# Cross attention's softmax sums: from VectorE's reduction to ScalarE's accumulator output, in a two-layer attention kernel on one core

## The chip, the core and the metric

The kernel runs on one NeuronCore of a Trainium2 chip. A core has a matrix engine (PE; its weight loads are a row of their own, PEld), VectorE (DVE), ScalarE (ACT), GpSimd (POOL) and SyncE (SP, which issues the transfers). Each engine works through its own instruction list in order and waits on semaphores for the others. The metric is the device time of one execution in microseconds, lower is better.

## The reference

Input is x (4 batches, 1024 rows, 256 columns) and a context of 77 rows for each batch. Layer 0 is pre-norm: causal, block-masked self attention (16 heads of 16 columns), cross attention to the context, and a feed-forward of 1024. Layer 1 is cross attention to the same context with 16 heads of 64, then a layer norm. All arithmetic of the reference is float32. The part that the change touches is the softmax of the two cross attentions:

```python
scores = jnp.einsum('bhqd,bhkd->bhqk', q, k) / jnp.sqrt(jnp.float32(Dh))
p = jax.nn.softmax(scores, axis=-1)
out = jnp.einsum('bhqk,bhkd->bhqd', p, v).transpose(0, 2, 1, 3).reshape(B, S, D)
```

For each row of x that is, per cross attention, 16 heads with 77 scores each: the maximum is taken, the exponentials are formed and summed, and each is divided by its head's sum.

## The kernel before

Work is cut into batches (b, 4), tiles of 128 rows (t, 8 in a batch), and for self attention windows (4 heads of 512 rows). The first 90 us or so build tables from the context. Then four batches follow each other, and the self attention of one batch is interleaved with the cross attentions and the feed-forward of the batch before it.

The names in the order lists stand for steps. In self attention, MAX is the matrix product whose result VectorE reduces to row maxima (line 1411), S is the score product that ScalarE evicts from PSUM through the exponential (line 1272), and VAL multiplies with the values (line 1127). PSUM has eight banks; five of them form one ring that nearly all matrix products share, so a product can only start when an earlier one's bank has been drained.

A cross attention of one tile (function `cross` gives its steps; k is 0 for layer 0 and 1 for layer 1) goes so. SC: four score products of 4 heads x 77 columns, each into a bank. MX (line 1439): VectorE takes the maxima of a bank, one reduction for 4 heads. EX (line 1310): ScalarE forms exponentials, four instructions for a bank, one for each head since the maximum enters as a bias that differs by head. NM (lines 1448 and 1449): after two banks, thus for 8 heads, VectorE sums 616 columns by head and takes the reciprocals; GpSimd then multiplies the 616 columns (line 1033). PT (line 1174 on PE, 1318 on ScalarE): the probabilities are transposed in three pieces. The product with the values ends it. There are 64 such cross attentions, so 256 banks, 1024 EX instructions and 128 NM steps.

The order of each engine's list comes from a planner in the kernel (`program_orders`). It holds a table of steps with a planned duration and what they come after (`program_ops`), and at each turn takes the step with the least planned start plus EAGER times its due time (`group_due`, from PERIOD and the other constants). Its planned durations decide only the order; on the chip each step starts when its engine has reached it and its semaphores have come. The banks of the ring are given out in the same run of the planner.

Of the kernel before, what the change touches and what calls it, by code (L numbers as in the profile page):

```python
# [28 lines left out]
ACT = mybir.ActivationFunctionType  # L29
AX = mybir.AxisListType  # L30
# [4 lines left out]
M = 77  # L35
# [71 lines left out]
def program_ops():  # L107
# [4 lines left out]
    def op(eng, name, b, t, i, us, *after, lat=0.0):  # L112
        ops[eng, name, b, t, i] = (us, lat, after)
# [4 lines left out]
    def tile(eng, name, b, t, i=0):  # L118

        return (eng, name, b + t // TT, t % TT, i)  # L120
# [14 lines left out]
    def cross(k, b, t, query, us):  # L135
        for c in range(BANKS):
            op("pe", "SC" + k, b, t, c, us, query, *([("sp", "LK0", b, 0, 0)] if k == "0" else [("sp", "LA1", b, 0, 0)]))
            op("dve", "MX" + k, b, t, c, 0.5, ("pe", "SC" + k, b, t, c), tile("act", "EX" + k, b, t - 1, c))
            op("act", "EX" + k, b, t, c, 1.05, ("dve", "MX" + k, b, t, c), ("act", "EX" + k, b, t, c - 1),
               *[tile("pe", "PT" + k, b, t - 1, x) for x in range(3)])  # L140
        for i in range(2):
            op("dve", "NM" + k, b, t, i, 1.1, ("act", "EX" + k, b, t, 2 * i + 1), tile("pool", "NM" + k, b, t - 1, i))
            op("pool", "NM" + k, b, t, i, 1.3, ("dve", "NM" + k, b, t, i))
        for i in range(3):
            op("pe", "PT" + k, b, t, i, 0.45 if i < 2 else 0.23, ("pool", "NM" + k, b, t, min(i, 1)))
            op("act", "PT" + k, b, t, i, 0.55 if i < 2 else 0.35, ("pe", "PT" + k, b, t, i))
        packed = each("act", "PT" + k, b, t, 3)
        if k == "0":
            op("pe", "PV0", b, t, 0, 11 * P * F + 0.05, *packed, ("sp", "LV0", b, 0, 0))
            op("act", "PV0", b, t, 0, 0.35, ("pe", "PV0", b, t, 0), tile("pe", "CO0", b, t - 1))  # L150
            op("pe", "CO0", b, t, 0, 2 * D * F, ("act", "PV0", b, t, 0))
            op("pool", "BO0", b, t, 0, 0.8, ("dve", "NSAO", b, t, 0))
            norm("CO0", b, t, [tile("pe", "LT3", b, t - 1)], ("pe", "CO0", b, t, 0), ("pool", "BO0", b, t, 0))
        else:
            op("pe", "CO1", b, t, 0, NCH * D * F + 0.05, *packed, ("sp", "LVW", b, 0, 0))
            norm("CO1", b, t, [], ("pe", "CO1", b, t, 0))
# [120 lines left out]
    return {k: (us, lat, [a for a in after if a in ops]) for k, (us, lat, after) in ops.items()}  # L277


PERIOD, FIRST, STRETCH, EAGER = 381.8092, 66.9176, 2.0, 0.0015  # L280
SELF_HALF, SELF_FIRST, SELF_STEP, MAX_AHEAD = 30.4166, 273.9245, 26.5733, 60.0
CTX_FIRST, CTX_STEP, CTX_LATE = -1.1993, 26.6827, 11.6763
PRE_NORM, PRE_SPLIT, PRE_HALF, FF_PLACE = 160.0, 163.3992, 24.2761, 1.0


def group_due(name, b, t, i):
# [137 lines left out]
def layers(nc, a, scr, out):  # L424
    ctx = ExitStack()
    with ctx:
# [430 lines left out]
        with nc.Block(no_gpsimd_drain=True) as block:  # L857
# [352 lines left out]
            def _(act):  # L1210
# [12 lines left out]
                for name, b, t, i in orders["act"]:  # L1223
# [49 lines left out]
                    elif name == "EVO":  # L1273
                        after(act, "pe", "VAL", b, t, len(SLOTS[t // NG]) - 1)
                        if t or b:
                            after(act, "pe", "OT", *((b, t - 1) if t else (b - 1, NW - 1)))
                        if t == 0 and b:
                            after(act, "dve", "NLN1", b, TT - 1)
                        act.activation(outT, bank[bank_of["VAL", b, t, 0][0]][:], ACT.Copy).then_inc(signal, 1)
                    elif name == "ATT":  # L1280
                        after(act, "pe", "SAO", *tile_before(b, t))
                        act.activation(attnT[:].rearrange("p k n -> p (k n)"), have(act, name, b, t)[:, 0:D], ACT.Copy).then_inc(signal, 1)
                    elif name == "LT2":
                        after(act, "pe", "CAQ", *tile_before(b, t))
                        gain_bias(have(act, name, b, t), x2T[:], "n2g", "n2b", signal)
                    elif name == "LT3":
                        gain_bias(have(act, name, b, t), x3T[:, t, :].rearrange("p (k n) -> p k n", k=KD), "n3g", "n3b", signal)
                    elif name == "XT4":
                        for c in range(BANKS):
                            after(act, "pe", "SC1", *tile_before(b, t), c)  # L1290
                        act.activation(x4T[:].rearrange("p k n -> p (k n)"), have(act, name, b, t)[:, 0:D], ACT.Copy).then_inc(signal, 1)
                    elif name == "PV0":
                        after(act, "pe", "CO0", *tile_before(b, t))
                        act.activation(o0T[:].rearrange("p k n -> p (k n)"), have(act, name, b, t)[:, 0:D], ACT.Copy).then_inc(signal, 1)
                    elif name == "CAQ":
                        for c in range(BANKS):
                            after(act, "pe", "SC0", *tile_before(b, t), c)
                        o = have(act, name, b, t)
                        for f in range(KD):
                            last = act.activation(q0T[:, f, :], o[:, f * P:(f + 1) * P], ACT.Identity, bias=cols["bcq"][:, f:f + 1])  # L1300
                        last.then_inc(signal, 1)
                    elif name in ("EX0", "EX1"):
                        k = int(name[2])
                        for c in range(3):
                            after(act, "pe", "PT" + name[2], *tile_before(b, t), c)
                        after(act, "dve", "MX" + name[2], b, t, i)
                        o = bank[bank_of["SC" + name[2], b, t, i][0]]
                        for r in range(H // BANKS):
                            h = H // BANKS * i + r
                            last = act.activation(prob[k][:, h * M:(h + 1) * M], o[:, r * M:(r + 1) * M], ACT.Exp, bias=neg16[:, k, h:h + 1])  # L1310
                        last.then_inc(signal, 1)
                    elif name in ("PT0", "PT1"):

                        x = packs.index((name, b, t))
                        if x:
                            after(act, "pe", PACKED_READER[packs[x - 1][0]], *packs[x - 1][1:])
                        c0, c1 = 4 * i, min(4 * i + 4, NCH)
                        act.copy(probT[:, c0:c1, :].rearrange("p c n -> p (c n)"), have(act, name, b, t, i)[:, 0:(c1 - c0) * P]).then_inc(signal, 1)  # L1318
                    elif name == "FF1":
                        for u in (2 * t - 2, 2 * t - 1):  # L1320
                            after(act, "pe", "FF2", *((b, u) if t else (b - 1, u + TT)))
                        o = have(act, name, b, t, i)
                        for f in (2 * i, 2 * i + 1):
                            last = act.activation(hid[:, f, :], o[:, f % 2 * 2 * P:(f % 2 + 1) * 2 * P], ACT.Relu, bias=cols["bf1"][:, f:f + 1])
                        last.then_inc(signal, 1)

            @block.vector
            def _(dve):
                chain = [0]

                def step(ins):

                    chain[0] += 1
                    ins.then_inc(vec, 1)
                    dve.wait_ge(vec, chain[0])
# [10 lines left out]
                for name, b, t, i in orders["dve"]:  # L1346
# [89 lines left out]
                    elif name in ("MX0", "MX1"):  # L1436
                        after(dve, "act", "EX" + name[2], *tile_before(b, t), i)
                        o = have(dve, "SC" + name[2], b, t, i)
                        dve.tensor_reduce(neg16[:, int(name[2]), 4 * i:4 * i + 4], o[:, 0:BC].rearrange("p (h m) -> p h m", m=M),  # L1439
                                          AX.X, ALU.max, negate=True).then_inc(signal, 1)  # L1440
                    elif name in ("NM0", "NM1"):
                        k, half = int(name[2]), H // 2
                        lo = i * half
                        x = prob[k][:, lo * M:(lo + half) * M].rearrange("p (h m) -> p h m", m=M)
                        after(dve, "act", "EX" + name[2], b, t, 2 * i)
                        after(dve, "act", "EX" + name[2], b, t, 2 * i + 1)
                        after(dve, "pool", name, *tile_before(b, t), i)
                        step(dve.reduce_sum(sum16[:, k, lo:lo + half], x, AX.X))  # L1448
                        dve.reciprocal(rec16[:, k, lo:lo + half], sum16[:, k, lo:lo + half]).then_inc(signal, 1)  # L1449


# [60 lines left out]
```

## Time and profile before

| | |
|---|---|
| median of 3 runs | 1614.21 us (1610.67 to 1617.28) |
| the profiled execution's own time | 1612.19 us |
| its span, first to last instruction | 1610.4 us |
| PE busy | 1549.6 us, 96% |
| weight loads (PEld) busy | 1065.4 us, 66% |
| DVE busy | 912.3 us, 57% |
| ACT busy | 919.1 us, 57% |
| POOL busy | 499.9 us, 31% |

A share of busy time is a mean over the span. The matrix engine's instructions overlap and their ends are modelled, so short waits between two of them do not show as idle time of PE; the row of the weight loads shows more of them. An engine's idle time is put down to what ended it.

### The profile page before, as it was taken

The numbers are of one execution on the slowest core, as the hardware profiler recorded it, in microseconds if no ns is written. First come the engines' busy times: TensorE is split into PE (matmuls) and PEld (weight loads), VectorE is DVE, ScalarE is ACT, GpSimd is POOL, SyncE is SP. The second block draws the span as 40 slices with busy tenths as digits, with TensorE's granted clock in tenths as the row PEclk, the third lists the DMA queues.
The fourth block names the chain that finished last, engine by engine and source line by source line (L and its number), as shares of the span: only waits on it lengthen the run. The fifth ranks groups of instructions, "written<-read, shape, count | busy, mean of one in ns | idle before, by whom it ended". The sixth has DMA issues, their size and how long they took to land. (4 is left out here: it accounts for less than half of the span.)

```text
span 1610.4 us, 26584 instructions
## 1 busy us (share of the span) xinstructions
PE 1549.6 (96%) x9434; PEld 1065.4 (66%) x9434; DVE 912.3 (57%) x1981; ACT 919.1 (57%) x2568; POOL 499.9 (31%) x803
## 2 busy tenths in 40 slices
PE   7889999999999999999999999999999999999996
PEld 5546655676776556676775567676665666787884
DVE  4477666266666764266758763357757663336322
ACT  2445557666555666656556556656465566656432
POOL 1403323252233123351332223342332223344222
PEclk8789999999999999999999999999999999999998
DMA  7551120003200101104100100214000000110000
GB/s 235 181 160 58 74 86 24 1 30 104 62 18 4 38 1 40 50 27 122 46 18 1 38 4 5 79 50 123 26 4 32 21 4 4 39 54 4 4 8 10
DMA packets 51956, 76.15 MB, mean 47 GB/s; under 512 B 8571, under 2 KB 45552, under 8 KB 49904
## 3 DMA queue, kind: packets, MB, share of 16 engines
q1 hardware_dynamic: 49632, 72.48, 14.2%
q10 hardware_dynamic: 2192, 1.97, 0.4%
q8 instruction: 75, 1.23, 0.3%
q14 instruction: 57, 0.47, 0.1%
HBM read 30.96 MB, written 17.98 MB: 30 GB/s over the span
## 5 line engine op out<-in xcount | busy, mean ns | idle before, releaser
L1411 DVE TENSOR_REDUCE mxp<-bank 128x1 f32<-128x512 f32 (+3 forms) x608 | 360.1, 652 | 49.8 <-PE bank L1096 27.5
L1272 ACT ACTIVATE U<-bank 128x512 f32<-128x512 f32 x576 | 324.4, 607 | 106.4 <-PE bank L1112 95.8
L1310 ACT ACTIVATE prob<-bank,neg 128x77 f32<-128x77 f32 x1024 | 246.7, 356 | 110.1 <-DVE neg L1439 109.8
L1033 POOL TENSOR_TENSOR prob<-prob,rec 128x616 f32<-128x616 f32 x128 | 156.9, 1227 | 308.8 <-DVE rec L1449 308.1
L1094 PE MATMUL bank<-KS,QS 97*128 97x512 bf16 (+3 forms) x768 | 207.8, 333 | 7.0 <-DVE mxp L1411 4.1
L1439 DVE TENSOR_REDUCE neg<-bank 128x4 f32<-128x308 f32 x256 | 118.1, 471 | 152.1 <-PE bank L1051 148.9
L1112 PE MATMUL bank<-QS,KS 99*128 99x512 bf16 (+3 forms) x768 | 198.2, 329 | 3.8 <-ACT U L1272 1.8
L1376 DVE TENSOR_TENSOR cur<-bank,cur 128x256 f32<-128x256 f32 x128 | 54.0, 422 | 220.1 <-PE bank L1051 219.7
L1007 POOL TENSOR_SCALAR_AFFINE_SELECT U<-U 128x512 f32<-128x512 f32 (+1 forms) x160 | 83.6, 544 | 248.8 <-ACT U L1272 248.7
L1127 PE MATMUL bank<-U,V 128*17 128x512 f32 (+3 forms) x1536 | 154.4, 490 | 4.3 <-POOL U L1007 4.1
L1051 PE MATMUL bank<-A,small 128*128 128x308 f32 x512 | 153.6, 427 | 0.0
L1051 PE MATMUL bank<-VW,probT 128*128 128x256 f32 x640 | 147.8, 387 | 1.3 <-ACT probT L1318 1.3
L1318 ACT COPY probT<-bank 128x512 f32<-128x512 f32 (+1 forms) x192 | 93.8, 530 | 87.8 <-PE bank L1174 87.2
L1016 POOL TENSOR_SCALAR norms<-norms 128x1 f32<-128x1 f32 x120 | 28.2, 235 | 366.7 <-DVE norms L1344 365.5
L1051 PEld LDWEIGHTS bank<-VW,probT 128*128 128x128 f32 x640 | 121.8, 194 | 22.9 <-ACT probT L1318 3.7
L1448 DVE TENSOR_REDUCE sum<-prob 128x8 f32<-128x616 f32 x128 | 101.2, 791 | 62.1 <-ACT prob L1310 61.8
L1094 PEld LDWEIGHTS bank<-KS,QS 97*128 97x128 bf16 x768 | 72.8, 99 | 88.9 <-DVE mxp L1411 49.0
L1112 PEld LDWEIGHTS bank<-QS,KS 99*128 99x128 bf16 x768 | 65.7, 98 | 98.6 <-ACT U L1272 63.5
L1051 PE MATMUL bank<-wf,hid 128*128 128x256 f32 x520 | 118.7, 380 | 0.8 <-ACT prob L1310 0.8
L1201 PE MATMUL bank<-attn,wf 128*128 128x256 f32 x512 | 116.1, 380 | 0.0
L1051 PEld LDWEIGHTS bank<-A,small 128*128 128x128 f32 x512 | 90.6, 191 | 34.2 <-issue 12.7
L1051 PEld LDWEIGHTS bank<-wf,hid 128*128 128x128 f32 x520 | 97.0, 190 | 15.8 <-ACT prob L1310 1.5
(159 smaller groups left out, 2317.4 us busy)
## 6 DMA issues: line engine op xcount, KB each, us to landing
QS<-U SPq DMA_DIRECT2D x96, 128.0 KB, 2.4
KS<-U SPq DMA_DIRECT2D x96, 128.0 KB, 2.4
out_y<-cur SPq DMA_DIRECT2D x32, 128.0 KB, 1.7
scr_VW<-VW SPq DMA_DIRECT2D x3, 1280.0 KB, 4.5
VW<-scr_VW SPq DMA_DIRECT2D x3, 1280.0 KB, 5.4
scr_A<-A SPq DMA_DIRECT2D x6, 616.0 KB, 4.3
A<-scr_A SPq DMA_DIRECT2D x3, 1232.0 KB
U<-in_x SPq DMA_DIRECT2D x24, 128.0 KB, 2.2
```

Of the source, the lines that this page charges most:

```text
L1033: pool.tensor_tensor(x, x, rec16[:, k, i * half:(i + 1) * half].unsqueeze(2).broadcast_to([P, half, M]), ALU.mult).then_inc(signal, 1)
L1051: last = pe.matmul(o, l, r, start=i == 0, stop=i == len(pairs) - 1)
L1094: last = pe.matmul(o[:, c:c + n], QS[0:MAX_ROW, hf, h, q:q + P], KS[0:MAX_ROW, k0 // HALF, h, 0:n], start=True, stop=not diag)
L1112: last = pe.matmul(o[:, c:c + n], KS[0:MAX_ROW + 2, j // 4, h, j % 4 * P:(j % 4 + 1) * P], QS[0:MAX_ROW + 2, hf, h, n0:HALF], start=True, ...
L1127: last = pe.matmul(o[32 * hd:32 * hd + VC, n0:HALF], V[:, j, g * G + hd, :], probs[:, k % 2, u, c:c + HALF - n0], start=i == 0, stop=i == ...
L1201: last = pe.matmul(o[:, f % 2 * 2 * P:(f % 2 + 1) * 2 * P], wf1[:, kk, f * P:(f + 1) * P], x3T[:, 2 * t:2 * t + 2, kk * P:(kk + 1) * P], s ...
L1272: act.activation(probs[:, k % 2, i % 4, :], have(act, name, b, t, i)[:], ACT.Exp).then_inc(signal, 1)
L1310: last = act.activation(prob[k][:, h * M:(h + 1) * M], o[:, r * M:(r + 1) * M], ACT.Exp, bias=neg16[:, k, h:h + 1])
L1318: act.copy(probT[:, c0:c1, :].rearrange("p c n -> p (c n)"), have(act, name, b, t, i)[:, 0:(c1 - c0) * P]).then_inc(signal, 1)
L1411: dve.reduce_max(mxp[:, t % 2, part, hd:hd + per, y], o[:, 0:per * w].rearrange("p (h n) -> p h n", h=per), AX.X).then_inc(signal, 1)
L1439: dve.tensor_reduce(neg16[:, int(name[2]), 4 * i:4 * i + 4], o[:, 0:BC].rearrange("p (h m) -> p h m", m=M), AX.X, ALU.max, negate=True).th ...
L1448: step(dve.reduce_sum(sum16[:, k, lo:lo + half], x, AX.X))
```

## The change

Each of the four exponential instructions of a bank gets a second output, `accum_out`, the sum over its 77 columns, written to the head's place in `sum16`. VectorE's reduction over 616 columns goes, and with it the semaphore step between it and the reciprocal. The planner's table gives EX 1.5 us in place of 1.05 and VectorE's part of NM 0.25 in place of 1.1, and the constants that place the steps are other ones. So all engines' orders are planned anew.

```diff
-            op("act", "EX" + k, b, t, c, 1.05, ("dve", "MX" + k, b, t, c), ("act", "EX" + k, b, t, c - 1),
+            op("act", "EX" + k, b, t, c, 1.5, ("dve", "MX" + k, b, t, c), ("act", "EX" + k, b, t, c - 1),
...
-            op("dve", "NM" + k, b, t, i, 1.1, ("act", "EX" + k, b, t, 2 * i + 1), tile("pool", "NM" + k, b, t - 1, i))
+            op("dve", "NM" + k, b, t, i, 0.25, ("act", "EX" + k, b, t, 2 * i + 1), tile("pool", "NM" + k, b, t - 1, i))
...
-PERIOD, FIRST, STRETCH, EAGER = 381.8092, 66.9176, 2.0, 0.0015
+PERIOD, FIRST, STRETCH, EAGER = 385.3669, 66.9176, 2.0, 0.0021
...
-                            last = act.activation(prob[k][:, h * M:(h + 1) * M], o[:, r * M:(r + 1) * M], ACT.Exp, bias=neg16[:, k, h:h + 1])
+                            last = act.activation(prob[k][:, h * M:(h + 1) * M], o[:, r * M:(r + 1) * M], ACT.Exp, bias=neg16[:, k, h:h + 1], accum_out=sum16[:, k, h:h + 1])
...
-                        x = prob[k][:, lo * M:(lo + half) * M].rearrange("p (h m) -> p h m", m=M)
                         after(dve, "act", "EX" + name[2], b, t, 2 * i)
                         after(dve, "act", "EX" + name[2], b, t, 2 * i + 1)
                         after(dve, "pool", name, *tile_before(b, t), i)
-                        step(dve.reduce_sum(sum16[:, k, lo:lo + half], x, AX.X))
                         dve.reciprocal(rec16[:, k, lo:lo + half], sum16[:, k, lo:lo + half]).then_inc(signal, 1)
```

ScalarE's list at the first cross attention of the first tile, before. L1272 is the eviction of a self-attention score bank, L1310 the exponentials of a cross-attention bank, L1300 the query of that cross attention, L1318 the copy of transposed probabilities:

```order
L1300 ACTIVATE small<-bank,bcq 128x128 x2
L1272 ACTIVATE U<-bank 128x512 x2
L1310 ACTIVATE prob<-bank,neg 128x77 x4
L1272 ACTIVATE U<-bank 128x512
L1310 ACTIVATE prob<-bank,neg 128x77 x4
L1272 ACTIVATE U<-bank 128x512 x2
L1318 COPY probT<-bank 128x512
L1282 ACTIVATE small<-bank 128x256
L1272 ACTIVATE U<-bank 128x512
L1279 ACTIVATE U<-bank 128x512
```

The same place of the changed kernel:

```order
L1300 ACTIVATE small<-bank,bcq 128x128 x2
L1272 ACTIVATE U<-bank 128x512 x2
L1310 ACTIVATE prob,sum<-bank,neg 128x77 x4
L1272 ACTIVATE U<-bank 128x512
L1318 COPY probT<-bank 128x512
L1282 ACTIVATE small<-bank 128x256
L1272 ACTIVATE U<-bank 128x512 x2
L1262 ACTIVATE mrow<-bank 32x128
L1279 ACTIVATE U<-bank 128x512
```

The four groups of exponentials still alternate with score evictions; each now has two outputs, and one eviction has moved from ahead of the copy to behind it.

VectorE's list at the same cross attention, before. L1411 reduces a MAX bank of self attention, L1439 takes the maxima of a cross-attention bank, L1448 and L1449 are the sum and the reciprocal:

```order
L1439 TENSOR_REDUCE neg<-bank 128x4 x3
L1411 TENSOR_REDUCE mxp<-bank 128x1 x2
L1439 TENSOR_REDUCE neg<-bank 128x4
L1448 TENSOR_REDUCE sum<-prob 128x8
L1449 RECIPROCAL rec<-sum 128x8
L1411 TENSOR_REDUCE mxp<-bank 128x1 x8
L1448 TENSOR_REDUCE sum<-prob 128x8
L1449 RECIPROCAL rec<-sum 128x8
L1421 TENSOR_TENSOR mxp<-mxp 128x16
```

The same place of the changed kernel, where the reciprocal is line 1447:

```order
L1439 TENSOR_REDUCE neg<-bank 128x4 x3
L1411 TENSOR_REDUCE mxp<-bank 128x1 x2
L1439 TENSOR_REDUCE neg<-bank 128x4
L1411 TENSOR_REDUCE mxp<-bank 128x1 x2
L1447 RECIPROCAL rec<-sum 128x8
L1411 TENSOR_REDUCE mxp<-bank 128x1 x6
L1447 RECIPROCAL rec<-sum 128x8
L1421 TENSOR_TENSOR mxp<-mxp 128x16
```

The two sums are gone, and two MAX reductions now stand ahead of the first reciprocal.

## Rows read from the trace of the kernel before

**Rows 1.** The page, part 1: busy us (share of the span), instructions.

```profile
span 1610.4 us, 26584 instructions
PE 1549.6 (96%) x9434; PEld 1065.4 (66%) x9434; DVE 912.3 (57%) x1981; ACT 919.1 (57%) x2568; POOL 499.9 (31%) x803
```

**Rows 2.** Waits, us in total, times, longest: weight loads (PEld) and PE.

```profile
PEld bank L1112 <- ACT U L1272: 63.5, 137, 1.0
...
PEld bank L1094 <- DVE mxp L1411: 49.0, 99, 1.3
...
PEld bank L1174 <- POOL prob L1033: 11.2, 9, 3.0
...
PEld bank L1051 <- DVE mxp L1411: 4.8, 12, 0.9
PEld bank L1051 <- ACT probT L1318: 4.3, 9, 1.1
PEld bank L1101 <- DVE msplit L1423: 3.4, 5, 1.6
PEld bank L1051 <- ACT prob L1310: 3.3, 7, 0.9
PEld bank L1094 <- ACT prob L1310: 3.1, 6, 0.9
...
PE bank L1174 <- POOL prob L1033: 8.4, 6, 2.5
...
PE bank L1112 <- ACT U L1272: 1.8, 6, 0.5
```

**Rows 3.** Groups by line and shape: busy us, mean ns of one, idle before.

```profile
L1112 PE MATMUL bank<-QS,KS 99*128 99x512 bf16 x384 | 131.6, 385 | 1.0
...
L1310 ACT ACTIVATE prob<-bank,neg 128x77 f32<-128x77 f32 x1024 | 246.7, 356 | 110.1 <-DVE neg L1439 109.8
L1318 ACT COPY probT<-bank 128x512 f32<-128x512 f32 x128 | 75.3, 601 | 87.4 <-PE bank L1174 86.9
...
L1318 ACT COPY probT<-bank 128x256 f32<-128x256 f32 x64 | 24.9, 389 | 0.5 <-PE bank L1174 0.3
...
L1448 DVE TENSOR_REDUCE sum<-prob 128x8 f32<-128x616 f32 x128 | 101.2, 791 | 62.1 <-ACT prob L1310 61.8
...
L1449 DVE RECIPROCAL rec<-sum 128x8 f32<-128x8 f32 x128 | 26.0, 203 | 4.4
```

**Rows 4.** The view of line 1310: duration ns min/median/max.

```profile
L1310 ACT ACTIVATE prob<-bank,neg x1024: 299/336/570, 250.5 to 1591.5; 128x77 f32<-128x77 f32 x171
```

**Rows 5.** Timeline, first cross attention: start us, us, engine, line, [idle before].

```profile
251.84 1.00 ACT L1310 ACTIVATE prob<-bank,neg 128x77 f32<-128x77 f32 x4
...
253.58 0.79 DVE L1448 TENSOR_REDUCE sum<-prob 128x8 f32<-128x616 f32 x1
...
254.52 4.92 DVE L1411 TENSOR_REDUCE mxp<-bank 128x1 f32<-128x512 f32 x8
...
255.22 0.39 PE L1094 MATMUL bank<-KS,QS 97*128 97x512 bf16 x1 [0.52 <-DVE mxp L1411]
...
260.92 0.60 PE L1112 MATMUL bank<-QS,KS 99*128 99x512 bf16 x2
```

**Rows 6.** Timeline of the last tile's second half of softmax.

```profile
1588.09 0.97 ACT L1310 ACTIVATE prob<-bank,neg 128x77 f32<-128x77 f32 x4 [4.59 <-DVE neg L1439]
1589.26 0.97 ACT L1310 ACTIVATE prob<-bank,neg 128x77 f32<-128x77 f32 x4 [0.20 <-DVE neg L1439]
...
1590.86 0.97 ACT L1310 ACTIVATE prob<-bank,neg 128x77 f32<-128x77 f32 x4 [0.63 <-DVE neg L1439]
...
1591.93 0.80 DVE L1448 TENSOR_REDUCE sum<-prob 128x8 f32<-128x616 f32 x1 [1.10 <-ACT prob L1310]
...
1592.76 0.20 DVE L1449 RECIPROCAL rec<-sum 128x8 f32<-128x8 f32 x1
1593.04 1.22 POOL L1033 TENSOR_TENSOR prob<-prob,rec 128x616 f32<-128x616 f32 x1 [0.72 <-DVE rec L1449]
```

More of the change, by code:

```diff
@@ L277, in program_ops @@
     return {k: (us, lat, [a for a in after if a in ops]) for k, (us, lat, after) in ops.items()}
-PERIOD, FIRST, STRETCH, EAGER = 381.8092, 66.9176, 2.0, 0.0015
-SELF_HALF, SELF_FIRST, SELF_STEP, MAX_AHEAD = 30.4166, 273.9245, 26.5733, 60.0
-CTX_FIRST, CTX_STEP, CTX_LATE = -1.1993, 26.6827, 11.6763
-PRE_NORM, PRE_SPLIT, PRE_HALF, FF_PLACE = 160.0, 163.3992, 24.2761, 1.0
+PERIOD, FIRST, STRETCH, EAGER = 385.3669, 66.9176, 2.0, 0.0021
+SELF_HALF, SELF_FIRST, SELF_STEP, MAX_AHEAD = 30.4166, 273.9245, 26.9093, 60.0
+CTX_FIRST, CTX_STEP, CTX_LATE = -0.037, 26.6097, 10.6258
+PRE_NORM, PRE_SPLIT, PRE_HALF, FF_PLACE = 147.3429, 169.1264, 25.0093, 1.0
 def group_due(name, b, t, i):
```

## Prediction

> **What bounds the kernel now.** I read the page's first part, then the waits of PE and of its weight loads, then the groups by line, then two stretches of the timeline. The page says PE: 1549.6 of 1610.4 us busy, with DVE and ACT at 57% each [rows 1]. The reader should not take 96% as "nothing to gain or lose but 61 us". Two S products in a row take 0.60 us [rows 5], of which the last one's own 0.385 us [rows 3], so they are spaced 0.215 us; over the whole run a 512-column S product occupies 131.6/384 = 0.343 us [rows 3]. The difference, 0.128 x 384 = 49 us, is at most what hides there as "busy". The weight loads show who is waited for: S for ScalarE's evictions 63.5 us in 137 waits, MAX for VectorE's reductions 49.0 us in 99 waits, PT for GpSimd's product 11.2 us [rows 2]. So PE is paced in many small pieces by ScalarE about as much as by VectorE, and both drain the same ring of banks. This change shifts work from one of the two to the other, and the question is which of the two waits moves more.
>
> **What the change takes away.** 128 sums of 791 ns, 101.2 us of VectorE [rows 3]; the 128 reciprocals (26.0 us) stay. DVE goes from 912.3 to 811.1 us. The lists ahead of this show what that is worth locally: at the first cross attention a sum and a reciprocal stand ahead of eight MAX reductions, and while these catch up PE waits 0.52 us for one of them [rows 5]. In the new list two reductions have moved ahead of the reciprocal.
>
> **What it adds.** 1024 accumulator outputs on ScalarE. No row shows one, so I bound it. Below: nothing, if the sum is formed as the columns stream through. Above: the engine finishes the exponential first, and the sum then leaves as an instruction of its own. Four exponentials take 0.97 us [rows 6] and one takes 336 ns [rows 4], so in a run they are spaced (970 - 336)/3 = 211 ns and overlap by 125. A copy costs (601 - 389)/256 = 0.83 ns a column, thus 389 - 212 = 177 ns without columns [rows 3]. The upper end is 125 + 177 = 302 ns. Between the ends I take 125 ns, the lost overlap alone. The nearest other row is one more exponential in the run without its columns, 211 - 64 = 147 ns; a read-out of one number should not cost more than that, and it cannot come before the last column, which costs the overlap. So 1024 x 0.125 = +128 us, and ACT goes from 919.1 to 1047.1 us (65%).
>
> The Trainium skill (ScalarE: Activation LUTs, What ACT_TABLE_LOAD costs) has a pointer-bias ACTIVATE at about 280 ns plus 0.833 ns a column and an overlap of about 93 ns between neighbours. For 77 columns that is 344 ns, which agrees with the 336 here [rows 4]; its overlap is smaller than the 125 that the rows give. By its 93 ns the addition would be 95 us in place of 128, and the sum below would come to about +4 us in place of +8; the measured overlap decides.
>
> **What queues behind it.** ScalarE works in order, and in self attention the four groups of exponentials alternate with S evictions (the order lists); each group becomes 0.97 + 4 x 0.125 = 1.47 us, so the fourth eviction there can be 2 us late, and with it the S product that wants the bank. The softmax chain itself hardly changes: half a softmax gains 2 x 0.5 us of exponentials at most and loses 0.79 plus the step behind it.
>
> **The sum.** I scale each wait of the weight loads with busy over idle time of the engine waited for; this is my choice of a rule for two engines that serve a common queue, with no row to prove it. ScalarE: 63.5 + 4.3 + 3.3 + 3.1 = 74.2 us [rows 2]; busy over idle goes from 919.1/691.3 = 1.330 to 1047.1/563.3 = 1.859, a factor of 1.398, +29.5 us. VectorE: 49.0 + 4.8 + 3.4 = 57.2 us [rows 2]; from 912.3/698.1 = 1.307 to 811.1/799.3 = 1.015, a factor of 0.776, -12.8 us. Net +16.7 us of waiting loads. A waiting load costs PE less than its length, since PE still streams the product before: PE's own row for S has 1.8 us [rows 2] against 63.5, and the hidden part was at most 49. I count half: +8.4 us, with none and all of it as the ends.
>
> The tail has nothing to hide behind. In the last tile the exponentials of three banks start at 1588.09, 1589.26 and 1590.86, and the last ends at 1591.83 [rows 6]; the reciprocal starts 0.93 us later, behind the sum. At 1.47 us each the groups run back to back from 1588.09 to 1592.50, and the reciprocal can start 0.1 us behind, at 1592.60 in place of 1592.76: -0.2 us, which I count as nothing. With a free accumulator it is -0.8, with 302 ns (2.18 us a group) +2.0.
>
> Against the profiled execution's 1612.19 us that is 1620.6. It lies 2.0 us under the median of the runs shown; +8.4 us on the median, 1614.21, gives **1623 us**, +0.5%.
>
> Bounds of the unknowns: at 0 ns ScalarE's term goes, which leaves -12.8 x 0.5 - 0.8 = -7.2 us (1607), or -13.6 (1601) if all of the waiting counts. At 302 ns ACT goes to 1228.3 us, busy over idle 3.214, factor 2.417, +105.1 - 12.8 = +92.3 us; half and the tail: +48 us (1662).
>
> **The rivals.**
>
> *Faster: a cheap accumulator.* PE's waits for PT go by way of the reciprocal and GpSimd: 11.2 us of loads in 9 waits and 8.4 us of PE in 6 [rows 2]. If the sum comes with the exponential, each of the 15 loses up to 0.93 us (the sum and its step), 14 us, half of it say 7. With all of VectorE's 12.8 and the tail's 0.8 that is -20.6 us, 1594 us. For it: POOL has plenty of idle time, and 109.8 us of ScalarE's idle time before the exponentials is itself waiting for VectorE's maxima [rows 3], which now come sooner. Against it: ScalarE's term grows with every nanosecond and eats VectorE's 12.8 us where busy over idle grows by 12.8/74.2 = 17%, which is at 981 us, +62 us, thus 61 ns a head. Under some 60 ns an accumulator this wins; above it, it does not. Chance 0.23.
>
> *No change that can be measured.* The orders are planned for longer exponentials, so evictions are placed ahead of them, and the 691 us in which ScalarE is idle [rows 1] take the 128. Then 1606 to 1622 us, 1614. For it: PE itself idles little for either engine. Against it: 137 waits for evictions [rows 2] exist with today's load. Chance 0.27.
>
> *Slower by more: the read drains ScalarE.* At 200 ns, ACT is at 1124 us, busy over idle 2.31, factor 1.739, +54.8 - 12.8 = +42 us: half of it 1635, all 1656. The Trainium skill (VectorE: DVE Perf Modes, Two Vector instructions with no wait between them) says of VectorE that an op that also writes out its accumulator is two instructions; no run here shows whether ScalarE's is. Chance 0.15.
>
> That the sums stay on VectorE is excluded by the lists, which have no sum left.
>
> **How the numbers follow.** My own case, +4 to +20 us (1618 to 1634), has 0.35. Some 0.5%, 8 us, is about what measurement can tell from no change; the own case lies above it in six parts of ten. Slower: 0.35 x 0.6 + 0.15 + a little of the second rival = 0.38. Faster: most of 0.23 and a little of the second, 0.24. Same: the rest, 0.38. The range leaves out about a tenth on each side: from 1600, inside the cheap accumulator's case, to 1645, inside the drained one's.
>
> **What the new profile would show.** ACT near 1047 us and DVE near 811 us; a lone group of four exponentials 1.4 to 1.5 us; weight loads of S waiting for ScalarE 80 to 95 us in place of 63.5, those of MAX for VectorE about 38 in place of 49.0; the last reciprocal following its exponentials within 0.2 us. I am wrong if the group stays under 1.2 us (the faster rival), if it takes 1.8 or more (the drained one), or if the waits follow the new order and not the two engines' load: the planner has placed every step anew, and that alone can move them either way.

## The result and the profile after

The changed kernel takes 1637.25 us (median of 4 runs, 1631.79 to 1639.59) where the kernel before takes 1614.64 in the same comparison: a ratio of 1.0139 (95% interval 1.0114 to 1.0164), +22.6 us. The forecast was 1623 us, +0.5%. The time lies in the forecast range (1600 to 1645 us) and on the forecast side of no change, but above the forecast's own case, which ended at 1634, and the loss is nearly three times the one that was worked out.

The page of the changed kernel, part 1, against [rows 1]:

```profile
span 1635.5 us, 27505 instructions
...
PE 1560.1 (95%) x9434; PEld 1068.0 (65%) x9434; DVE 821.8 (50%) x1853; ACT 1008.2 (62%) x3592; POOL 499.1 (31%) x803
```

VectorE lost 90.5 us, ScalarE gained 89.1 us and 1024 instructions. So the accumulator output is an instruction of its own, and the groups by line show it (columns as in [rows 3]):

```profile
L1310 ACT ACTIVATE prob<-bank,neg 128x77 f32<-128x77 f32 x1024 | 321.7, 358 | 73.3 <-DVE neg L1439 73.0
...
L1310 ACT ACTIVATION_READ_ACCUMULATOR prob<-bank,neg 128x1 f32 x1024 | 242.3, 240 | 0.0
```

The 240 ns of a read are not its price, since it overlaps its neighbours. The price is seen in the timeline of the first group of the first cross attention, where exponential and read alternate:

```profile
249.96 0.33 ACT L1310 ACTIVATE prob<-bank,neg 128x77 f32<-128x77 f32 x1 [0.74 <-DVE neg L1439]
250.18 0.19 ACT L1310 ACTIVATION_READ_ACCUMULATOR prob<-bank,neg 128x1 f32 x1
250.28 0.32 ACT L1310 ACTIVATE prob<-bank,neg 128x77 f32<-128x77 f32 x1
...
251.08 0.21 ACT L1310 ACTIVATION_READ_ACCUMULATOR prob<-bank,neg 128x1 f32 x1
251.18 0.61 ACT L1272 ACTIVATE U<-bank 128x512 f32<-128x512 f32 x1
```

Over the four heads the spacing is (251.18 - 249.96)/4 = 0.305 us, against the 0.211 worked out for before: +94 ns a head in this group. Over the whole run ScalarE's busy time grew by 89.1 us, which is 87 ns for each of the 1024 reads. A group lasts from 249.96 to 251.29, 1.3 us.

The waits of the changed kernel, against [rows 2]:

```profile
PEld bank L1112 <- ACT U L1272: 66.0, 127, 1.7
...
PEld bank L1094 <- DVE mxp L1411: 47.0, 118, 1.1
...
PE bank L1094 <- DVE mxp L1411: 6.9, 25, 0.8
...
PEld bank L1051 <- ACT prob L1310: 4.7, 13, 0.9
...
PE bank L1174 <- ACT prob L1310: 4.7, 7, 0.9
...
PE bank L1046 <- ACT prob L1310: 4.5, 5, 2.0
...
PE bank L1112 <- ACT U L1272: 5.9, 10, 1.3
```

Neither of the two large waits moved as forecast: that of S for ScalarE's evictions is 66.0 us against 63.5, that of MAX for VectorE 47.0 against 49.0. What grew are small rows: PE itself now waits 5.9 us for evictions (1.8 before), and PE and its loads together wait 20.5 us in 41 waits for banks that the exponentials hold (10.8 us in 23 before). These increases are 6.6 us for S and 9.7 for the exponentials. They stand in lists planned anew, in which each product has other neighbours than before, so a comparison line by line with the old lists says little. Most of the experiments therefore keep the old lists.

The tail of the changed kernel, against [rows 6]:

```profile
1615.35 0.33 ACT L1310 ACTIVATE prob<-bank,neg 128x77 f32<-128x77 f32 x1 [4.15 <-DVE neg L1439]
...
1618.87 0.27 ACT L1310 ACTIVATION_READ_ACCUMULATOR prob<-bank,neg 128x1 f32 x1
...
1619.23 0.20 DVE L1447 RECIPROCAL rec<-sum 128x8 f32<-128x8 f32 x1 [1.47 <-ACT prob L1310]
```

The reciprocal starts 0.09 us behind the last read and 3.88 us behind the first exponential; before, that was 4.67 us. The tail gained 0.8 us, so the loss lies in the body.

### The profile page after: what moved, and what is told of

It reads as the page before. It is cut to its first block, busy times and chain, and to the rows that moved or that the text cites. A ratio compares the mean times of both kernels' runs of the same rounds, so it can differ in the third digit from the quotient of the medians.

```text
span 1635.5 us, 27505 instructions
## 1 busy us (share of the span) xinstructions
PE 1560.1 (95%) x9434; PEld 1068.0 (65%) x9434; DVE 821.8 (50%) x1853; ACT 1008.2 (62%) x3592; POOL 499.1 (31%) x803
## 4 chain that ended last, share of the span: by engine, by line
PE 80%; ACT 7%; DVE 4%; issue 2%; SPq 1%; POOL 1%; DMA 1%; DVEq 0%; ACTq 0%; POOLq 0%
PE bank L1051 36%; PE bank L1127 8%; PE bank L1112 7%; PE bank L1201 6%; PE bank L1094 6%; PE bank L1184 5%; PE bank L1174 4%; ACT prob L1310 3%; DVE mxp L1411 2%; ACT U L1272 2%; PE bank L1063 2%; PE bank L1046 2%; PE bank L1157 2%; SPq L955 1%; PE bank L1096 1%
## 5 line engine op out<-in xcount | busy, mean ns | idle before, releaser
L1411 DVE TENSOR_REDUCE mxp<-bank 128x1 f32<-128x512 f32 (+3 forms) x608 | 359.8, 654 | 59.5 <-PE bank L1096 38.0
L1272 ACT ACTIVATE U<-bank 128x512 f32<-128x512 f32 x576 | 325.3, 610 | 102.8 <-PE bank L1112 97.1
L1310 ACT ACTIVATE prob<-bank,neg 128x77 f32<-128x77 f32 x1024 | 321.7, 358 | 73.3 <-DVE neg L1439 73.0
L1310 ACT ACTIVATION_READ_ACCUMULATOR prob<-bank,neg 128x1 f32 x1024 | 242.3, 240 | 0.0
L1439 DVE TENSOR_REDUCE neg<-bank 128x4 f32<-128x308 f32 x256 | 120.2, 477 | 205.8 <-PE bank L1051 203.0
L1094 PE MATMUL bank<-KS,QS 97*128 97x512 bf16 (+3 forms) x768 | 206.3, 334 | 10.1 <-DVE mxp L1411 6.9
L1318 ACT COPY probT<-bank 128x512 f32<-128x512 f32 (+1 forms) x192 | 94.4, 531 | 69.1 <-PE bank L1174 68.6
L1094 PEld LDWEIGHTS bank<-KS,QS 97*128 97x128 bf16 x768 | 73.2, 99 | 88.4 <-DVE mxp L1411 47.0
L1201 PEld LDWEIGHTS bank<-attn,wf 128*128 128x128 f32 x512 | 96.1, 190 | 20.2 <-issue 4.8
```

Of the source, the lines that this page charges most:

```text
L1094: last = pe.matmul(o[:, c:c + n], QS[0:MAX_ROW, hf, h, q:q + P], KS[0:MAX_ROW, k0 // HALF, h, 0:n], start=True, stop=not diag)
L1201: last = pe.matmul(o[:, f % 2 * 2 * P:(f % 2 + 1) * 2 * P], wf1[:, kk, f * P:(f + 1) * P], x3T[:, 2 * t:2 * t + 2, kk * P:(kk + 1) * P], s ...
L1272: act.activation(probs[:, k % 2, i % 4, :], have(act, name, b, t, i)[:], ACT.Exp).then_inc(signal, 1)
L1411: dve.reduce_max(mxp[:, t % 2, part, hd:hd + per, y], o[:, 0:per * w].rearrange("p (h n) -> p h n", h=per), AX.X).then_inc(signal, 1)
```

## The experiments

Two theories were tried against each other at first. **Load**: ScalarE's added time, wherever it falls, makes PE wait for banks, and the removed sums give little back. **Order**: the new plan, with other constants, is what costs. From e5 on a third stands beside them, **bank**: what costs is that the bank of a longer group of exponentials comes back late. Later runs ask whether the accumulator itself is special, where on ScalarE added time hurts, and whether taking time off the exponentials gives it back. Ratios are to the kernel before in runs on the same chip, with 95% intervals; microseconds are the ratio less one, times the median of that kernel before.

### e1, e2: the two halves of the change apart

e1 keeps the plan and constants of before and takes the accumulator code. Its edit against the changed kernel, three of its six lines:

```diff
-PERIOD, FIRST, STRETCH, EAGER = 385.3669, 66.9176, 2.0, 0.0021
+PERIOD, FIRST, STRETCH, EAGER = 381.8092, 66.9176, 2.0, 0.0015
...
-            op("act", "EX" + k, b, t, c, 1.5, ("dve", "MX" + k, b, t, c), ("act", "EX" + k, b, t, c - 1),
+            op("act", "EX" + k, b, t, c, 1.05, ("dve", "MX" + k, b, t, c), ("act", "EX" + k, b, t, c - 1),
...
-            op("dve", "NM" + k, b, t, i, 0.25, ("act", "EX" + k, b, t, 2 * i + 1), tile("pool", "NM" + k, b, t - 1, i))
+            op("dve", "NM" + k, b, t, i, 1.1, ("act", "EX" + k, b, t, 2 * i + 1), tile("pool", "NM" + k, b, t - 1, i))
```

Expected: 

> The accumulator outputs with the order of before: the planner's table and constants are those of before, VectorE's sums are gone. Theory load (ScalarE's 89 us of extra work delays evictions whatever the order): 1630 to 1640 us, the loss is all here. Theory order (the newly planned order costs the time, the accumulators next to nothing): 1605 to 1618 us.

Measured: 1634.89 us, ratio 1.0144 (1.0125 to 1.0162), +23.2 us.

e2 keeps the new plan and puts VectorE's sum back, again as an edit of the changed kernel:

```diff
-                            last = act.activation(prob[k][:, h * M:(h + 1) * M], o[:, r * M:(r + 1) * M], ACT.Exp, bias=neg16[:, k, h:h + 1], accum_out=sum16[:, k, h:h + 1])
+                            last = act.activation(prob[k][:, h * M:(h + 1) * M], o[:, r * M:(r + 1) * M], ACT.Exp, bias=neg16[:, k, h:h + 1])
...
+                        step(dve.reduce_sum(sum16[:, k, lo:lo + half], x, AX.X))
```

Expected: 

> The order of the changed kernel with VectorE's sums and no accumulator outputs. Theory order: 1630 to 1645 us. Theory load: 1608 to 1620 us, ScalarE busy 919 us again.

Measured: 1648.35 us, ratio 1.0209 (1.0189 to 1.0229), +33.7 us. Its waits show what was planned without sums and now finds them:

```profile
PE bank L1094 <- DVE mxp L1411: 15.8, 34, 1.1
...
PEld bank L1094 <- DVE mxp L1411: 58.7, 124, 1.5
```

The whole loss is there without the new plan (e1), so the plan is not needed for it; nor does it give anything back. It fits only the code that it was planned for: with sums in it, MAX waits 15.8 us on PE where the kernel before has 4.1. But the two halves do not add up: the plan alone costs 33.7 us, the code alone 23.2, both together 22.6. In the new plan, going from sums to accumulators even gains 11 us. So e1 shows that the accumulator code suffices for a loss of this size in the old order, and not how the changed kernel's own 22.6 us split in the new one.

### e3, e4: accumulators added alone, sums removed alone

e3 is the kernel before with accumulators written to a tile that nobody reads; VectorE keeps its sums:

```diff
-                            last = act.activation(prob[k][:, h * M:(h + 1) * M], o[:, r * M:(r + 1) * M], ACT.Exp, bias=neg16[:, k, h:h + 1])
+                            last = act.activation(prob[k][:, h * M:(h + 1) * M], o[:, r * M:(r + 1) * M], ACT.Exp, bias=neg16[:, k, h:h + 1], accum_out=spare16[:, k, h:h + 1])
```

Expected: 

> The kernel before with the accumulator outputs added, written to a spare tile that nothing reads; VectorE's sums stay. ScalarE's term by itself. Theory load: 1630 to 1645 us, at least the time of the old order with accumulators alone. Theory order: within 8 us of before, 1606 to 1622 us. The forecast's rule with the measured 89 us gives half of 74.2 x 0.21, +8 us.

Measured: 1638.01 us, ratio 1.0160 (1.0146 to 1.0174), +25.8 us.

e4 is the kernel before without any sums, so that the probabilities are divided by one:

```diff
+                dve.memset(sum16[:], 1.0).then_inc(vec, 1)
...
-                        step(dve.reduce_sum(sum16[:, k, lo:lo + half], x, AX.X))
```

Expected: 

> The kernel before without any sums: VectorE's reductions are left out and no accumulator takes their place, so the probabilities are divided by one. VectorE's term by itself. The forecast's rule gives -6 to -14 us, 1600 to 1608 us. If PE's waits do not follow VectorE's load: 1610 to 1618 us.

Measured: 1603.56 us, ratio 0.9941 (0.9928 to 0.9953), -9.5 us.

With e1 this is a square in one order of steps: accumulators cost 25.8 us beside the sums and 23.2 + 9.5 = 33 us without them; taking the sums away gives 9.5 us alone and 25.8 - 23.2 = 2.6 us beside accumulators. So the gain on VectorE is real, but most of it goes once ScalarE is late.

The page of e3 and its waits show where the 25.8 us go. Before, PE and its loads waited for the banks of the exponentials (line 1310) 10.8 us in 23 waits, the two longest rows of the loads being in [rows 2]; in e3 it is 46.2 us in 82:

```profile
PE 1557.5 (95%) x9434; PEld 1067.5 (65%) x9434; DVE 914.3 (56%) x1981; ACT 1002.3 (61%) x3592; POOL 499.5 (31%) x803
```

```profile
PE bank L1094 <- ACT prob L1310: 6.5, 14, 0.8
...
PE bank L1174 <- ACT prob L1310: 7.8, 11, 1.6
...
PEld bank L1051 <- ACT prob L1310: 6.9, 13, 1.0
...
PEld bank L1094 <- ACT prob L1310: 12.8, 20, 1.1
...
PEld bank L1112 <- ACT U L1272: 68.3, 149, 1.1
```

MAX products (L1094), transposes of probabilities (L1174) and products of line 1051, which serves the feed-forward among others, come to a ring bank that a group of exponentials has not given back. PE's own waits, without its loads, rose from 50.0 to 67.8 us in all, and the rows for these banks hold 17.6 of the 17.8. The loads' waits for evictions (L1272), on which the prediction put nearly all of ScalarE's weight, grew by only 4.8 us.

### e5, e6: half the added time, at two places

e5 puts two one-column copies on ScalarE behind each group of exponentials, after the group's signal; e6 puts one behind each of 576 evictions of line 1272. Both are the kernel before otherwise.

```diff
                         last.then_inc(signal, 1)
+                        for r in range(2):
+                            act.copy(spare[:, spent[0] % 32:spent[0] % 32 + 1], expo[:])
```

Expected of e5: 

> The kernel before, with VectorE's sums, and behind each group of four exponentials, after the group has signalled that its bank is free, two copies of one column on ScalarE (512 copies, some 0.18 us each by the copy's price without columns, about 90 us): the same load at the same places, but the group's own bank is given back on time. Theory load (any 90 us on ScalarE cost a third): 1633 to 1642 us. Theory bank (the bank of a longer group comes back late, and other products wait for it): clearly less than the accumulators' +24 us, 1618 to 1630 us, since only groups that follow each other directly are late.

Measured: 1619.73 us, ratio 1.0027 (1.0008 to 1.0046), +4.4 us, with ACT at 960.7 us.

```diff
                         act.activation(probs[:, k % 2, i % 4, :], have(act, name, b, t, i)[:], ACT.Exp).then_inc(signal, 1)
+                        act.copy(spare[:, spent[0] % 32:spent[0] % 32 + 1], expo[:])
```

Expected of e6: 

> The kernel before, with VectorE's sums, and one copy of one column on ScalarE behind each of the 576 self-attention score evictions (about 100 us of load, none of it at the exponentials of cross attention). Theory load, which is also the forecast's rule that scaled the waits for score evictions: 1633 to 1642 us. Theory bank: 1614 to 1624 us.

Measured: 1619.63 us, ratio 1.0031 (1.0017 to 1.0044), +5.0 us; its page:

```profile
PE 1552.9 (96%) x9434; PEld 1063.0 (66%) x9434; DVE 913.1 (56%) x1981; ACT 960.4 (59%) x3144; POOL 499.7 (31%) x803
```

A copy in e5 cost 41.6/512 = 81 ns, less than half of what the expectation assumed, and one in e6 41.3/576 = 72 ns. So both doses are near 42 us, half of the accumulators' 83 in e3, and the 1633 to 1642 us that theory load named for 90 to 100 us were not put to the test. At this dose the place does not matter within the intervals, and the loss is small: half the accumulators' load costs a fifth of their loss or less.

### e7: another plan

The changed kernel with the constants of before, and exponentials planned at 1.3 us:

```diff
-            op("act", "EX" + k, b, t, c, 1.5, ("dve", "MX" + k, b, t, c), ("act", "EX" + k, b, t, c - 1),
+            op("act", "EX" + k, b, t, c, 1.3, ("dve", "MX" + k, b, t, c), ("act", "EX" + k, b, t, c - 1),
```

Expected: 

> The changed kernel with the exponentials planned at 1.3 us in place of 1.5 (a group now takes 1.2 us on the chip, against 0.97 planned as 1.05) and the constants of before. If the changed kernel's remaining loss comes from the over-long planned duration or the constants: 1618 to 1628 us. If any order must pay for the accumulators: 1630 to 1645 us.

Measured: 1639.58 us, ratio 1.0169 (1.0150 to 1.0187), +27.3 us. Three orders with the same accumulators lie at 1634.9, 1637.3 and 1639.6 us: no plan tried gets under the cost.

### e8, e9: the full dose without an accumulator

Both add 1024 one-column copies to the kernel before: e8 four behind each group, after its signal; e9 one ahead of each exponential, so that the group's own signal comes later.

```diff
                         last.then_inc(signal, 1)
+                        for r in range(4):
+                            act.copy(spare[:, spent[0] % 32:spent[0] % 32 + 1], expo[:])
```

Expected of e8: 

> The kernel before, with VectorE's sums, and four copies of one column behind each group of four exponentials, after its signal (1024 copies). Two copies raised ScalarE's busy time by 42 us, so four give about 83 us, as much as the accumulators did. Theory load: the accumulators' +24 us, 1634 to 1642 us. Theory bank: about twice the two copies' +5, 1620 to 1628 us.

Measured: 1632.31 us, ratio 1.0123 (1.0099 to 1.0147), +19.8 us, between what the two theories named. Its page and the two rows that stand against those of e3 (L1095 and L1175 are L1094 and L1174 there):

```profile
PE 1555.2 (95%) x9434; PEld 1067.4 (66%) x9434; DVE 913.8 (56%) x1981; ACT 1000.7 (61%) x3592; POOL 499.7 (31%) x803
```

```profile
PE bank L1175 <- ACT prob L1312: 5.0, 9, 1.2
...
PEld bank L1095 <- ACT prob L1312: 6.8, 11, 0.9
```

```diff
                             h = H // BANKS * i + r
+                            act.copy(spare[:, spent[0] % 32:spent[0] % 32 + 1], expo[:])
                             last = act.activation(prob[k][:, h * M:(h + 1) * M], o[:, r * M:(r + 1) * M], ACT.Exp, bias=neg16[:, k, h:h + 1])
```

Expected of e9: 

> The same four copies, but one ahead of each exponential of the group, so that the group's signal, which gives its bank back and lets the softmax go on, comes later by all four. No accumulator output. Theory bank: as the accumulators, 1633 to 1642 us, with PE's waits for the exponentials' banks near the 46 us of the accumulators' kernel. Theory load: the same time as with the four copies behind the group. A third way, that something in the accumulator itself costs the time: within 5 us of the copies behind the group, and both well under the accumulators.

Measured: 1639.28 us, ratio 1.0165 (1.0140 to 1.0191), +26.6 us; its page and the same waits:

```profile
PE 1559.6 (95%) x9434; PEld 1067.8 (65%) x9434; DVE 914.0 (56%) x1981; ACT 1002.4 (61%) x3592; POOL 499.5 (30%) x803
```

```profile
PE bank L1175 <- ACT prob L1314: 7.8, 11, 1.6
...
PEld bank L1095 <- ACT prob L1314: 12.9, 20, 1.1
```

e9 is e3 without an accumulator, and gives e3's time (+26.6 against +25.8), ScalarE's busy time (1002.4 against 1002.3) and its waits: for all banks of the exponentials together 46.7 us in 82 waits against 46.2 in 82. Nothing about the accumulator is special, then: it is 83 us of ScalarE, put where the exponentials are. Of these 26 us some 20 are there when only what stands behind the group on ScalarE is late (e8); the other 6 or 7 come when the group's own signal is late too, and with it its bank and its softmax (e9 less e8). The six or seven is the weaker number: the intervals are 0.5% wide and just overlap. And the subtraction splits the time, not the waits: in e8 the banks of the exponentials account for only 24.4 us, while the S products wait longer for evictions, 72.8 us of loads against 63.5 before and 5.2 us of PE against 1.8.

### e10, e11: a ring of seven banks

Both give the two banks of the S products to the common ring, so that all products share seven; e10 has VectorE's sums, e11 the accumulators.

```diff
-BANKS_OF = {"o": (7,), "st": (0, 1), "any": (2, 3, 4, 5, 6)}
+BANKS_OF = {"o": (7,), "any": (0, 1, 2, 3, 4, 5, 6)}
...
-                              ("st", "S")) for n in names.split()}
+                              ("any", "S")) for n in names.split()}
```

Expected of e10: 

> The kernel before with the two banks of the self-attention scores put into the common ring, so that all products but the values share seven banks in place of five and two; VectorE sums, the planner orders anew. Taken by itself: 1600 to 1640 us, its order is a new one; it is the base for the next run.

Measured: 1688.38 us, ratio 1.0462 (1.0437 to 1.0488).

Expected of e11: 

> The same seven-bank ring and the same order with the accumulator outputs in place of VectorE's sums. Theory bank: with more banks to choose from the accumulators cost less than the 21 us of the same swap with five banks: 5 to 15 us over the seven-bank kernel with sums. Theory load: again 18 to 25 us over it.

Measured: 1701.53 us, ratio 1.0556 (1.0530 to 1.0582). The accumulators cost 13 us here in place of 23, but e10 is 75 us slower than the kernel before and waits for other things (113 us for VectorE's MAX reductions). The waits for the exponentials' banks grow with the accumulators as they do in the old ring, from 14.3 us in e10 to 48.0 in e11, so seven banks did not take these waits away. Whether more banks would hide the accumulators in an order that is no worse than that of before stays open.

### e12, e13: time taken off the exponentials

e12 takes one maximum for the four heads of a bank, so that one exponential over 308 columns does the work of four; VectorE's sums stay and the plan is that of before.

```diff
-                        for r in range(H // BANKS):
...
+                        act.activation(prob[k][:, i * BC:(i + 1) * BC], o[:, 0:BC], ACT.Exp, bias=neg16[:, k, 4 * i:4 * i + 1]).then_inc(signal, 1)
...
-                        dve.tensor_reduce(neg16[:, int(name[2]), 4 * i:4 * i + 4], o[:, 0:BC].rearrange("p (h m) -> p h m", m=M),
-                                          AX.X, ALU.max, negate=True).then_inc(signal, 1)
+                        dve.tensor_reduce(neg16[:, int(name[2]), 4 * i:4 * i + 1], o[:, 0:BC], AX.X, ALU.max, negate=True).then_inc(signal, 1)
```

Expected: 

> The kernel before, in its own order, with one maximum for the four heads of a bank in place of one for each head, so that one exponential of 308 columns replaces four of 77; VectorE's sums by head stay. By the rows of 308-column evictions (432 to 517 ns) ScalarE saves some 0.4 us a bank, 100 us in all, at the very places where the accumulators added 83 us. Theory place (ScalarE's time between maxima and bank release is paid for by PE, both ways): 1585 to 1602 us. Theory convex (only added load hurts, because ScalarE's slack is used up; what is taken away was hidden): 1606 to 1616 us.

Measured: 1606.45 us, ratio 0.9949 (0.9929 to 0.9970), -8.2 us, with ScalarE 107 us less busy. The time falls at the lower edge of theory convex: most of what is taken away was hidden. A maximum shared by four heads leaves less precision to a head whose scores lie far below it; no run tries other inputs. The page and the row of the exponentials:

```profile
PE 1541.5 (96%) x9434; PEld 1063.5 (66%) x9434; DVE 910.6 (57%) x1981; ACT 812.1 (51%) x1800; POOL 500.6 (31%) x803
```

```profile
L1308 ACT ACTIVATE prob<-bank,neg 128x308 f32<-128x308 f32 x256 | 130.5, 521 | 139.5 <-DVE neg L1436 139.3
```

e13 is e12 with the exponentials planned at 0.65 us:

```diff
-            op("act", "EX" + k, b, t, c, 1.05, ("dve", "MX" + k, b, t, c), ("act", "EX" + k, b, t, c - 1),
+            op("act", "EX" + k, b, t, c, 0.65, ("dve", "MX" + k, b, t, c), ("act", "EX" + k, b, t, c - 1),
```

Expected: 

> The same with the exponentials planned at 0.65 us in place of 1.05 and the constants of before, thus in a new order. If the order adds nothing by itself, within 8 us of the run with the order of before; the new orders so far lay 2 to 35 us above the old one for the same work, so 1600 to 1630 us is as likely.

Measured: 1597.89 us, ratio 0.9891 (0.9865 to 0.9918), -17.6 us. This one beats both kernels. It is a different way to save, not a repair of the change: it takes ScalarE's fixed cost per head away where the change adds to it.

With VectorE's sums kept and the order of before, ScalarE's time at the exponentials against the kernel's time then reads:

| ScalarE | kernel | waits for the exponentials' banks | run |
|---|---|---|---|
| -107 us | -8.2 us | 4.2 us | e12 |
| 0 | 0 | 10.8 us | before |
| +42 us, behind the group | +4.4 us | 17.5 us | e5 |
| +82 us, behind the group | +19.8 us | 24.4 us | e8 |
| +83 us, inside the group | +26.6 us | 46.7 us | e9 |
| +83 us, accumulators | +25.8 us | 46.2 us | e3 |

The curve bends: some 0.1 us per us up to +42 us, and (19.8 - 4.4)/(81.6 - 41.6) = 0.4 beyond. My reading, which no run isolates: the first part falls where PE does not yet need the bank, and what comes on top is late for it.

## Why the prediction missed, step by step

**VectorE's load**: 811.1 us forecast, 821.8 measured; 90.5 of the sums' 101.2 us went (89.1 in e4). **Its worth**, -6.4 us at half weight with -12.8 as an end, is the right size alone (e4: -9.5), but the sum added it to ScalarE's term as if the two were independent. Beside accumulators it gave 2.6 us (e1 against e3). The loads' waits of MAX that should have fallen to 38 us stand at 47.0. In the order of before they do fall, to 40.4 us in e1, but to 42.1 in e3 as well, where the sums stay: most of that fall is not the sums' doing.

**The accumulator's price** was too high: 125 ns taken, 87 measured (81 in the order of before: e3's 83.2 us for 1024), inside the bounds of 0 and 302; ScalarE is at 1008.2 us and not at 1047, and a lone group takes 1.3 us, not 1.4 to 1.5. The reasoning was half right: the output is an instruction of its own, as the upper bound supposed, and costs less than the lost overlap, as the upper bound did not. The Trainium skill (VectorE: DVE Perf Modes, Two Vector instructions with no wait between them) has an op that also writes out its accumulator as two instructions; the 1024 reads in the trace show the same on ScalarE. Its 93 ns of overlap (ScalarE: Activation LUTs, What ACT_TABLE_LOAD costs), set aside for the measured 125, lies nearer to the 81 to 87 ns that a read added; whether the two have a common cause no run here shows.

**What queues behind it** went nearly as worked out: at the first cross attention the fourth eviction starts 4.76 us behind the first exponential before and 6.25 us in the changed kernel, 1.5 us later, where up to 2 was forecast:

```profile
250.52 0.97 ACT L1310 ACTIVATE prob<-bank,neg 128x77 f32<-128x77 f32 x4 [0.74 <-DVE neg L1439]
...
255.28 0.74 ACT L1272 ACTIVATE U<-bank 128x512 f32<-128x512 f32 x1
```

```profile
249.96 0.33 ACT L1310 ACTIVATE prob<-bank,neg 128x77 f32<-128x77 f32 x1 [0.74 <-DVE neg L1439]
...
256.21 0.72 ACT L1272 ACTIVATE U<-bank 128x512 f32<-128x512 f32 x1
```

What this lateness costs, and whom, is the next step.

**The rule of weighing is the step that failed**: "I scale each wait of the weight loads with busy over idle time of the engine waited for", and "I count half". Fed with the load that ScalarE really has in e3 (1002.3 us of 1610.4, busy over idle 1.648 against 1.330, a factor of 1.239), it turns 74.2 us of waits into +17.8 us and half of that into +9 us. Measured is +25.8: ScalarE's term was mis-sized about threefold, and the price taken too high hid part of that (with it the term was 14.8 us). It failed twice. It scales waits that exist, and so put 63.5 of its 74.2 us on the evictions, which it expected at 80 to 95 us and which barely grew (66.0 in the changed kernel, 68.3 in e3); the waits that came were for banks of the exponentials, 10.8 us before and 46.2 in e3, of which the sum held 6.4. And it weighs added time by a mean over the run, where the cost bends: 42 us cost 4 to 5, the next 40 cost 15.

**The tail** went as worked out: the reciprocal within 0.2 us (0.09), and a gain that does not matter (0.2 us forecast, 0.8 measured).

**The rivals.** The cheap accumulator is out: its point of decision was put at 61 ns a head, and the price is above it. The drained read named the right form (a second instruction) and the right time (1635), but at 200 ns a head; at 87 ns its own working would give less than the forecast, so it met the time by luck, with a price that is not there. No change by planning is out: no plan tried hides the load (the changed kernel and e7).

**What stays open.** That ScalarE's time at the exponentials suffices for the loss is shown (e3, e9), and in the old order the rows say for which banks PE waits. In the changed kernel's own order these rows are smaller (20.5 us) at the same loss. PE's own waits, without its loads, grew there by 13.8 us (50.0 to 63.8): the rows for the exponentials' banks by 8.3, those of S for evictions by 4.1, those for MAX reductions by 3.3, others fell. Nearly all the rest of the 25.1 us between the two spans stands as PE's busy time, 10.5 us more, of which PE's lower clock, below, is at most 8.5. Why the new order spreads the loss like this is open.

## What to carry to other kernels

To price work moved between two engines that both feed a nearly full PE, take its time at the place in the list where it lands, ask which bank or buffer the longer step holds and what stands behind it, and try two doses, since the cost can bend upward as it did here; the mean idle share of the engine (here 43%) promised nothing. An added output of one number can be an instruction of its own: multiply it by the count (1024 x 87 ns) before setting it against a saving with few, long instructions (128 x 791 ns). Here, where four exponentials of 77 columns take 0.97 us and one of 308 takes 0.52, fewer and wider instructions (e12, e13) gave what moving the work did not.

## What the runs showed of the hardware

A one-column instruction on ScalarE adds far less to its busy time than its own duration: a copy 81 ns (e9, where its rows last 232 ns), an accumulator read 81 ns (e3, 250 ns) to 87 ns (the changed kernel, 240 ns). In the order of before copy and read cost the same.

PE's granted clock fell to its lower level in stretches of the changed kernel that came right behind a wait. The windows of 379.50 to 387.00 us (length; then busy us and count of PE, PEld, DVE, ACT, POOL; granted clock, DMA share, GB/s) and the wait in the timeline:

```profile
379.50:383.60 4.10, 1.87 (x10) 1.13 (x11) 3.45 (x9) 4.00 (x22) 2.22 (x4) 1.00 0.60 161
383.60:387.00 3.40, 3.40 (x6) 1.34 (x5) 0.80 (x2) 2.41 (x16) 0.50 (x1) 0.50 0.16 42
```

```profile
379.60 0.33 ACT L1310 ACTIVATE prob<-bank,neg 128x77 f32<-128x77 f32 x1 [1.69 <-DVE neg L1439]
...
380.72 0.21 ACT L1310 ACTIVATION_READ_ACCUMULATOR prob<-bank,neg 128x1 f32 x1
...
381.08 0.41 PE L1046 MATMUL bank<-ident,small 128*128 128x128 f32 x2 [1.98 <-ACT prob L1310]
```

PE stood 1.98 us for a group of exponentials with reads, was busy 1.87 of 4.10 us, and then ran 3.4 us at 0.50 of full clock, 1.2 GHz. Over 120 to 1560 us the kernel before has no such stretch and a mean granted clock of 1.00; the changed one has five and 0.99:

```profile
120.00:1560.00 1440.00, 1403.85 (x8713) 956.95 (x8712) 742.06 (x1674) 934.27 (x3341) 453.83 (x728) 0.99 0.12 36
```

Five times 3.4 us at half speed cost at most 8.5 of the 22.6 us. In one profile each, e4 has 6.8 us of such stretches, e8 10.2, e3 and e9 17.1, and e1 37.5.

The clock is the smaller part of the loss, as executions with the same mean granted clock show, on whichever chip. At 0.980 the kernel before took 1617.25 and 1617.67 us, e3 1637.27 and 1637.76, e9 1637.26 to 1639.88: about 20 us remain. At 0.978 it took 1621.65 us and the changed kernel 1639.59, at 0.982 it took 1613.77 to 1616.85 and the changed kernel 1637.31: 18 to 24 us remain. Between e8 and e9, 5 us remain at 0.979 (1637.47 and 1642.43) and 7 at 0.981 (1632.40 and 1632.54, against 1639.28), so the 6 or 7 us of their medians are not the clock's in the main. The kernel before alone lay between 1606.21 us at 0.988 and 1623.76 at 0.979.
